# A two-layer mixture-of-experts kernel: a later split of the shared expert's input, another order of steps where attention begins, and q and k stacked in contiguous rows

## The diff under test

In the tail, the split of the next part's input stands behind both up products of a part and no longer behind the first. The lists of first steps are ordered in another way and are shorter: what is left out of them falls back to the order of the round. The pacing of the first gathers (`first_gots`) changes with them; gathers of batch 0 are now paced too. And the stacking of q and k uses 6 transfers of 64 source partitions for each of the two, to 16 contiguous partitions each, where it used 3 for q and 6 for k to partitions 4 apart.

```diff
@@ experts0_order
                     late = pt, i
-                    if pt >= TAIL and i == 0 and pt + 1 < NPT:
-                        yield "split_x", pt + 1
@@
-            elif nxt == TAIL:
+            elif nxt < NPT:
                 yield "split_x", nxt
@@
     PE_FIRST = (
-        (7, "x_turn", 0), (8, "matrix", 0), (11, "norm_turn", 0), (12, "qk", 0, 0), (12, "qk", 0, 1),
-        (13, "v", 0), (13, "turn_qk", 0, 0), (13, "turn_qk", 0, 1), (16, "x_turn", 1), (18, "matrix", 1),
-        (20, "scores", 0, 0, 0), (20, "scores", 0, 0, 1), (20, "scores", 0, 0, 2), (20, "tail_done", 0),
-        (20, "norm_turn", 1), (20, "scores", 0, 1, 0), (20, "qk", 1, 0), (20, "qk", 1, 1), (20, "v", 1),
-        (20, "turn_p", 0, 0, 2), (20, "scores", 0, 1, 1), (20, "turn_p", 0, 0, 0), (20, "scores", 0, 1, 2))
+        (9, "x_turn", 0), (10, "matrix", 0), (12, "norm_turn", 0), (13, "qk", 0, 0), (13, "qk", 0, 1),
+        (15, "turn_qk", 0, 0), (15, "turn_qk", 0, 1), (16, "v", 0), (17, "x_turn", 1), (18, "matrix", 1),
+        (20, "tail_done", 0), (20, "scores", 0, 0, 0), (20, "scores", 0, 0, 1), (20, "scores", 0, 0, 2),
+        (20, "norm_turn", 1), (20, "qk", 1, 0), (20, "qk", 1, 1))
     DVE_FIRST = (
-        (9, "combine", 0, 0), (10, "combine", 0, 1), (16, "casts", 0), (16, "matrix", 0), (16, "norm", 0, 0),
-        (16, "scale", 0, 0), (23, "qk", 0, 0), (23, "qk", 0, 1), (24, "values_begin", 0), (24, "combine", 1, 0),
...
+        (11, "combine", 0, 0), (13, "combine", 0, 1), (18, "casts", 0), (18, "matrix", 0), (18, "norm", 0, 0),
+        (18, "scale", 0, 0), (24, "qk", 0, 0), (24, "qk", 0, 1), (25, "combine", 1, 0), (25, "values_begin", 0),
...
     first_gots = {
-        (1, 0): (s_lin_ps, tail_unit(TAIL + 2, 0)), (1, 1): (s_lin_ps, tail_unit(TAIL + 2, 1)), (1, 2): (s_xc_ps, 1),
...
+        (0, 1): (s_lin_ps, tail_unit(TAIL, 1)), (0, 2): (s_gate_ps, tail_unit(TAIL + 1, 0)),
...
+        (0, 7): (s_down, down_at[TAIL, 1] + 1),
...
@@ stack
-        for part in range(NPART):
-            if x == 0:
-                e.dma_start(QS[b % 2][part::RSTEP, :, :].bitcast(F32),
-                            parts_qk[:, 0, part // 2, :, :].bitcast(F32)).then_inc(s_stack[0], 16)
-                continue
-            for s in range(HQ):
-                heads_ = slice(s * P // HQ, (s + 1) * P // HQ)
-                rows_ = slice(s * P // HQ + part, (s + 1) * P // HQ, RSTEP)
-                e.dma_start(KS[b % 2][rows_, s, :, :].bitcast(F32),
-                            parts_qk[heads_, 1, part % 2, :, :].bitcast(F32)).then_inc(s_stack[1], 16)
+        for s in range(HQ):
+            for part in range(NPART):
+                rows_ = slice(s * P // HQ + part * HD, s * P // HQ + (part + 1) * HD)
+                high_low = part % 2 if x else part // 2
+                dst = KS[b % 2][rows_, s, :, :] if x else QS[b % 2][rows_, :, :]
+                e.dma_start(dst.bitcast(F32), parts_qk[s * P // HQ:(s + 1) * P // HQ, x, high_low, :, :].bitcast(F32)).then_inc(
+                    s_stack[x], 16)
```

More of the change, by code:

```diff
@@ L1100, in _build @@
     NPART = 3
-    RSTEP = P // (HQ * HD)
     NPN = 2
@@ L1241, in _build @@
-    DVE_FIRST = (
-        (9, "combine", 0, 0), (10, "combine", 0, 1), (16, "casts", 0), (16, "matrix", 0), (16, "norm", 0, 0),
-        (16, "scale", 0, 0), (23, "qk", 0, 0), (23, "qk", 0, 1), (24, "values_begin", 0), (24, "combine", 1, 0),
[L1244 to L1247, removed]
+        (9, "x_turn", 0), (10, "matrix", 0), (12, "norm_turn", 0), (13, "qk", 0, 0), (13, "qk", 0, 1),
@@ new lines, in _build @@
+        (15, "turn_qk", 0, 0), (15, "turn_qk", 0, 1), (16, "v", 0), (17, "x_turn", 1), (18, "matrix", 1),
+        (20, "tail_done", 0), (20, "scores", 0, 0, 0), (20, "scores", 0, 0, 1), (20, "scores", 0, 0, 2),
+        (20, "norm_turn", 1), (20, "qk", 1, 0), (20, "qk", 1, 1))
+    DVE_FIRST = (
+        (11, "combine", 0, 0), (13, "combine", 0, 1), (18, "casts", 0), (18, "matrix", 0), (18, "norm", 0, 0),
+        (18, "scale", 0, 0), (24, "qk", 0, 0), (24, "qk", 0, 1), (25, "combine", 1, 0), (25, "values_begin", 0),
+        (27, "split", 0, 0), (27, "split", 0, 1), (28, "combine", 1, 1), (32, "matrix", 1), (32, "norm", 1, 0),
+        (32, "scale", 1, 0), (34, "tail_done", 0), (34, "row_max", 0, 0, 0),
+        (34, "row_max", 0, 0, 1), (34, "row_max", 0, 0, 2), (34, "values_begin", 1), (34, "qk", 1, 0), (34, "qk", 1, 1))
@@ L1248, in _build @@
     ACT_FIRST = (
-        (12, "x_turn", 0), (17, "norm_turn", 0), (19, "v", 0), (19, "split", 0, 0), (19, "split", 0, 1), (24, "x_turn", 1),
-        (24, "tail_done", 0), (24, "exp", 0, 0, 0), (24, "exp", 0, 0, 1), (24, "norm_turn", 1), (24, "exp", 0, 0, 2),
-        (24, "exp", 0, 1, 0), (24, "v", 1), (24, "turn_p", 0, 0, 2), (24, "turn_p", 0, 0, 0), (24, "exp", 0, 1, 1))
+        (14, "x_turn", 0), (18, "norm_turn", 0), (21, "split", 0, 0), (21, "split", 0, 1), (24, "v", 0), (24, "x_turn", 1),
@@ L1252, in _build @@
+        (24, "tail_done", 0), (24, "exp", 0, 0, 0), (24, "exp", 0, 0, 1), (24, "exp", 0, 0, 2), (24, "norm_turn", 1))
     POOL_FIRST = (
         *((0, "got", 0, t, k) for t in range(TB) for k in range(K0)), (0, "blocks", 0),
-        (0, "got", 1, 0, 0), (0, "got", 1, 0, 1), (0, "got", 1, 0, 2), (0, "norm", 0, 0), (0, "got", 1, 0, 3),
+        (0, "got", 1, 0, 0), (0, "got", 1, 0, 1), (0, "norm", 0, 0), (0, "got", 1, 0, 2), (0, "got", 1, 0, 3),
         (0, "got", 1, 1, 0), (0, "got", 1, 1, 1), (0, "got", 1, 1, 2), (0, "rows", 0), (0, "qk", 0, 0), (0, "qk", 0, 1),
-        (0, "got", 1, 1, 3), (0, "blocks", 1), (0, "norm", 1, 0), *((0, "got", 2, 0, k) for k in range(K0)),
@@ L1257, in _build @@
-        (0, "got", 2, 1, 0), (0, "got", 2, 1, 1), (0, "qk", 1, 0), (0, "qk", 1, 1), (0, "got", 2, 1, 2), (0, "got", 2, 1, 3))
+        (0, "got", 1, 1, 3), *((0, "got", 2, t, k) for t in range(TB) for k in range(K0)), (0, "norm", 1, 0), (0, "qk", 1, 0),
+        (0, "qk", 1, 1), (0, "blocks", 1))
     SP_FIRST = (
@@ L1326, in _build, with stacked @@
     N_ATTN_IN = 16 * 5
-    def stacked(x, b):
-        return 16 * NPART * (HQ if x else 1) * (b + 1)
+    def stacked(b):
+        return 16 * HQ * NPART * (b + 1)
     def wait_routed(e):
@@ L1412, in _build @@
     first_gots = {
-        (1, 0): (s_lin_ps, tail_unit(TAIL + 2, 0)), (1, 1): (s_lin_ps, tail_unit(TAIL + 2, 1)), (1, 2): (s_xc_ps, 1),
[L1414 to L1417, removed]
+        (0, 1): (s_lin_ps, tail_unit(TAIL, 1)), (0, 2): (s_gate_ps, tail_unit(TAIL + 1, 0)),
+        (0, 3): (s_lin_ps, tail_unit(TAIL + 1, 0)), (0, 4): (s_gate_ps, tail_unit(TAIL + 1, 1)),
+        (0, 5): (s_lin_ps, tail_unit(TAIL + 1, 1)), (0, 6): (s_down, down_at[TAIL, 0] + 1),
+        (0, 7): (s_down, down_at[TAIL, 1] + 1),
+        (1, 0): (s_down, down_at[TAIL + 1, 0] + 1), (1, 1): (s_down, down_at[TAIL + 1, 1] + 1),
+        (1, 2): (s_lin_ps, tail_unit(TAIL + 3, 0)), (1, 3): (s_gate_ps, tail_unit(TAIL + 3, 1)),
+        (1, 4): (s_lin_ps, tail_unit(TAIL + 3, 1)), (1, 5): (s_xn_turned, 1), (1, 6): (s_down, down_at[TAIL + 2, 0] + 1),
+        (2, 0): (s_lin_ps, tail_unit(TAIL + 4, 1)), (2, 1): (s_v_ps, 1), (2, 2): (s_down, down_at[TAIL + 3, 0] + 1),
+        (2, 3): (s_x1_turned, 2), (2, 4): (s_xc_ps, 2), (2, 5): (s_down, down_at[TAIL + 4, 0] + 1),
+        (2, 6): (s_down, down_at[TAIL + 4, 1] + 1)}
     def pool_attn(e):
@@ L1478, in pe_scores @@
             for x in range(2):
-                e.wait_ge(s_stack[x], stacked(x, b))
+                e.wait_ge(s_stack[x], stacked(b))
         if G >= 1:
@@ L1648, in act_attn @@
                 if b >= 1:
-                    e.wait_ge(s_stack[d[0]], stacked(d[0], b - 1))
+                    e.wait_ge(s_stack[d[0]], stacked(b - 1))
                 e.activation(parts_qk[:, d[0], 0, :, :], bank2(light_bank["turn_qk", b, d]), ACT.Copy).then_inc(s_qk_hi, 1)
```

## The program it belongs to

```python
# layer 0
out = einsum('ech,ehd->ecd', silu(xe @ w1) * (xe @ w3), w2) * buf_w
z = jax.nn.silu(xf @ sw1) * (xf @ sw3) @ sw2          # the shared expert, all 4096 tokens
x = x + (y + z)                                       # y: the experts' results, added per token
# layer 1
x1 = einsum('bti,bio->bto', x, W[cat_ids]) + b        # one matrix for each batch
h = layernorm(x1)
q, k, v = split(h @ Wqkv)                             # 16 heads of 16
q, k = rope(q), rope(k)
scores = einsum('bqhd,bkhd->bhqk', q, k) / sqrt(hd)
probs = softmax(where(causal, scores, -1e9))
x1 = x1 + (probs @ v) @ Wproj
...
x = x + x1 + moe(layernorm(x1))                       # 8 experts, top 2
```

## Where the time went without the edit

| | |
|---|---|
| time, median of 3 runs | 1519.43 us (1516.48 to 1522.14) |
| profiled execution | 1516.48 us, span 1514.7 us |
| PE busy (matmul) | 1400.1 us, 92% |
| DVE busy | 1061.0 us, 70% |
| ACT busy | 898.6 us, 59% |
| POOL busy | 651.7 us, 43% |
| hardware queue of transfers | 119.89 MB, 24.4% of 16 engines |

### One profiled run, no edit

The page is one execution under the profiler, slowest core; times in us unless marked ns, Lnnn a source line. Parts: engine busy times, 40 slices in busy tenths (PEclk is TensorE's granted clock), DMA queues, the critical chain, the costliest instruction groups (busy, mean ns, idle before and its releaser), DMA issues.

```text
span 1514.7 us, 26339 instructions
## 1 busy us (share of the span) xinstructions
PE 1400.1 (92%) x9265; PEld 1191.5 (79%) x9265; DVE 1061.0 (70%) x2514; ACT 898.6 (59%) x2092; POOL 651.7 (43%) x624
## 2 busy tenths in 40 slices
PE   7987899999999999889999999998829999999997
PEld 5765799999999997667786776776618888888886
DVE  2998577777777776678897887885436676666654
ACT  5775355555555553368887887888626455465452
POOL 0221344444344414555556566653444435445333
PEclk9997899999999999999999999999759999999999
DMA  5431156666665634334354454342422443234212
GB/s 172 126 99 37 60 153 171 171 178 176 171 185 172 171 102 124 94 125 134 112 157 114 117 142 120 104 141 71 126 71 71 92 103 94 39 98 100 40 22 29
DMA packets 133587, 173.53 MB, mean 115 GB/s; under 512 B 20725, under 2 KB 105536, under 8 KB 133456
## 3 DMA queue, kind: packets, MB, share of 16 engines
q1 hardware_dynamic: 105296, 119.89, 24.4%
q0 software_dynamic: 28160, 51.96, 17.1%
HBM read 107.28 MB, written 42.08 MB: 99 GB/s over the span
## 4 chain that ended last, share of the span: by engine, by line
PE 47%; issue 4%; ACT 2%; POOL 1%; another core or an unknown queue 1%; DVE 1%; DMA 1%; POOLq 0%; ACTq 0%; DVEq 0%
PE banks L941 12%; PE banks L1981 8%; PE banks L1469 5%; PE banks L1512 4%; PE banks L1983 4%; PE banks L1565 3%; PE banks L451 2%; PE banks L1525 2%; PE banks L1486 1%; PE banks L1527 1%; PE banks L1957 1%; PE banks L1596 1%; PE banks L1579 1%; PE banks L1493 1%
## 5 line engine op out<-in xcount | busy, mean ns | idle before, releaser
L941 PE MATMUL banks<-hi_x,hi_w 128*128 128x320 f32 (+1 forms) x832 | 289.3, 348 | 9.5 <-DVE hidden L976 4.8
L941 PE MATMUL banks<-lo_x,hi_w 128*128 128x320 f32 (+1 forms) x832 | 287.4, 345 | 0.0
L941 PE MATMUL banks<-hi_x,lo_w 128*128 128x320 f32 (+1 forms) x832 | 287.1, 345 | 0.0
L882 POOL DMA_INDIRECT xe<-pooled,idx x160 | 159.4, 997 | 233.3 <-DVE hidden L976 104.0
L1616 ACT ACTIVATE PN<-banks,smax 128x256 f32<-128x256 f32 (+1 forms) x512 | 180.2, 441 | 12.9 <-DVE smax L1722 12.9
L1442 POOL DMA_INDIRECT got<-done,slot x128 | 125.8, 983 | 139.2 <-DVE smax L1722 70.6
L1981 PE MATMUL banks<-down_w,hi_h 128*128 128x512 f32 x512 | 184.1, 402 | 0.0
L1942 POOL DMA_INDIRECT out<-X,tab x64 | 100.2, 1565 | 187.1 <-DVE X L2046 157.6
L941 PEld LDWEIGHTS banks<-hi_x,hi_w 128*128 128x128 f32 x832 | 159.6, 192 | 24.5 <-issue 8.5
L941 PEld LDWEIGHTS banks<-hi_x,lo_w 128*128 128x128 f32 x832 | 159.2, 191 | 13.6
L941 PEld LDWEIGHTS banks<-lo_x,hi_w 128*128 128x128 f32 x832 | 159.6, 192 | 12.1
(11 more groups left out here) (194 smaller groups left out, 3302.8 us busy)
## 6 DMA issues: line engine op xcount, KB each, us to landing
w<-in_L_ffn_w SPq DMA_DIRECT2D x96, 256.0 KB
done<-res SPq DMA_DIRECT2D x31, 640.0 KB
BIG<-in_L_ffn_W SPq DMA_DIRECT2D x16, 1024.0 KB
QS<-parts_qk SPq DMA_DIRECT2D x48, 256.0 KB
KS<-parts_qk SPq DMA_DIRECT2D x96, 128.0 KB
mask<-in_c_masks SPq DMA_DIRECT2D x16, 257.0 KB, 2.9
pooled<-XF SPq DMA_DIRECT2D x16, 256.0 KB, 3.3
WS<-in_L_cond_W SPq DMA_DIRECT2D x16, 256.0 KB
```

Of the source, the lines that this page charges most:

```text
L882: e.indirect_dma_start(xe[:, n % NXE, i, :], None, pooled, bass.IndirectOffsetOnAxis(ap=idx0[:, n * NS0 + i:n * NS0 + i + 1], axis=0)).the ...
L941: last = e.matmul(o, a[i], b[j], start=start and k == 0, stop=stop and k == 2, skip_group_check=True)
```

## Timing with the edit

Change in run time: +0.6%.

The changed kernel takes 1525.41 us (median of 8 runs, 1523.96 to 1529.37), the kernel before 1516.93 us in 8 runs beside it: the ratio is 1.006 (95% interval 1.0045 to 1.0076), and the medians differ by 8.5 us. The profiled execution took 1527.55 us, with a span of 1525.8 us. The profiled execution of the kernel before (1516.48 us) is among its fast ones (up to 1522.14 us here, up to 1526 beside the experiments), so that the two spans differ by 11.1 us, more than the medians.

A forecast was written before the change was run, and what follows sets the result against it. TensorE was taken as the limit, busy 383.20 of 400 us in the attention rounds, with only the hand-over able to move. Terms: -2.8 + 3.0 + 1 + 1.5 + 4 - 2 + 1 = about +6 us, giving 1525 us, from 1517 to 1536.

The forecast's parts named there:

- Removed, 2.8 us of waiting for X: Hand-over: the transpose of the first batch asked for X too early; two places later X is ready, saving 2.8 us.
- Added, 3.0 us for the split behind both products: After the first shared part of the tail, no down product hides the later split: about 3.0 us of idle TensorE.
- The 1 us for the later parts: Later shared parts of the tail: a down product of about 2.9 us covers the split; 0.3 us each for three.
- The step that waits for the last sum into X (tail_done) ahead of the first scores, 1.5 us: Behind the tail: tail_done now stands ahead of the first scores, adding 1.5 us.
- The transpose of q and k waits for the rotation, 4 us: Behind the tail: fewer steps stand between the qk product and its transpose, which waits about 4 us for the rotation.
- The wait of 4.6 us for the split q and k (parts_qk), expected to go in part (2 us): Behind the tail, at a later step: 4.6 us of waiting, of which 2 us were expected to go.
- The slower clock, 1 us: Hand-over: an idle start at the lower clock costs 1 us more.
- The stacking, nothing: Rounds: 12 transfers instead of 9, 0.6 us more issue each; some 14 us before the scores, so no effect expected.
- slow transfers as a way to 1540 us through every round: Rounds: if narrower rows make transfers several times slower, every round pays 1 to 2 us, 1540 us or more.

## Review

### Why the prediction was right, and where its steps missed

The prediction was 1525 us, within 1517 to 1536, and the kernel takes 1525.41 us against 1516.93. That the number was met to half a microsecond is in part luck: a sum of about 6 us was added to 1519.43 us, the median of 3 runs of the kernel before, where the difference is 8.5 us to the 1516.93 us of 8 runs. It gave 0.55 to no difference and 0.38 to a slower kernel; the difference is small, but the interval of the ratio (1.0045 to 1.0076) leaves out 1. The place was right: the loss is in the hand-over from the shared expert's tail to attention (from the first product of the tail to the first residual of batch 0), which is 9.2 us longer, and the 400 us of attention rounds are unchanged (383.62 us of TensorE against 383.20).

The main cause is the new order of the first steps. The kernel before took 1520.3 to 1520.6 us in the runs beside the following ones, and the ratios are to these. With only the order put back the changed kernel took 1522.61 us, a ratio of 1.0012 instead of 1.006; with only the order changed the kernel before took 1523.72 us (1.0029). The main place in the order is two steps, which were moved together and not one by one. TensorE's first scores now stand behind the step that waits for the last sum into X, and GpSimd's power for the layer norm of batch 1 stands behind gathers that wait for the last down product. Down product, gather, power, scale, sum, scores ran one after the other, and TensorE waited 5.5 us. With these two steps moved back and the rest of the new order kept the kernel took 1517.43 us, a ratio of 0.9969 against 1.0029.

In the full change this chain has company. The stacking transfers to contiguous partitions are slow, and land at 636.95 us, 2.4 us behind the chain, so that TensorE waited 7.6 us. Spreading the rows to 4 apart alone left the ratio at 1.006; moving the two steps alone left it at 1.0056; both together gave 1.0027. Ahead of the first scores each chain hid the other: they came 2.1, 1.0 and 5.2 us nearer to the start of the tail. What keeps the kernel with both cures 8.8 us behind the one with the new order and the two steps moved back alone (0.9969) is not shown; the late split and the 12 transfers are what they differ by, and the late split alone cost 2.0 us. With the old order the same slow transfers cost 0.9 us of waiting, since the stacking there began some 14 us before TensorE was ready for the scores (615.58 to 629.4 us), against 9.9 us in the changed kernel (619.40 to 629.32).

Term by term:

- Removed, 2.8 us of waiting for X: right, the wait is gone.
- Added, 3.0 us for the split behind both products: right, 2.7 us of idle time. The 1 us for the later parts was not there: no other wait for a split shows in the changed kernel. With the late split alone there was a second wait, of 0.8 us, and a ratio of 1.0013.
- The step that waits for the last sum into X (tail_done) ahead of the first scores, 1.5 us: the term that was most mis-sized. With the order alone changed TensorE waited 5.5 us there. The prediction did not follow what that sum stands behind: VectorE's scale, GpSimd's power, and the paced gathers.
- The transpose of q and k waits for the rotation, 4 us: nearly right, 3.3 us. The wait of 4.6 us for the split q and k (parts_qk), expected to go in part (2 us), went whole. Not in the sum were the normed input of batch 1, for which TensorE waited 3.5 us instead of 1.2, and the exponentials, whose wait of 2.4 us went.
- The slower clock, 1 us: too small, 2.2 us on nearly the same matmuls (99.17 against 96.96 us).
- The stacking, nothing: right for the rounds, wrong for batch 0, where TensorE waited 7.6 us for the rows of k. The argument (14 us between the last issue and the first scores that need the rows) was made for the rounds and not for the hand-over, where the last of the 12 transfers was issued at 627.46 us and TensorE stood ready 1.9 us later, at 629.32. The prediction had named slow transfers as a way to 1540 us through every round; they were slow, and no round paid.

So the sum of 6 us came near the measured 8.5 with two misses, tail_done and the stacking, that overlapped and were partly made up for by the wait that went. That they nearly balanced is luck.

### What to carry to other kernels

When a wait is moved ahead of other work on the critical engine, follow what releases it back through every queue: an instruction with nothing to wait for is late if it stands in an in-order queue behind one that is paced for another reason. Two chains that end close together at one wait, here 2.4 us apart, hide each other, so that mending either shows little; the second name in the list of waits appears only once the first is cut. Slack read in the steady rounds need not hold in the first one.

### What the runs showed of the hardware

Where a transfer's partitions lie sets how long it occupies the transfer engines. All 12 stacking transfers of a batch move 128 KB from 64 partitions to 16. In the full window from their first issue to the first scores, to contiguous rows (the changed kernel), and with the rows 4 apart and the two steps moved back:

```profile
619.40:636.97 17.57, 9.91 (x69) 9.33 (x70) 9.30 (x20) 1.83 (x3) 9.02 (x9) 0.93 0.94 153
```
```profile
619.43:630.26 10.83, 9.93 (x70) 9.34 (x70) 8.29 (x19) 1.83 (x3) 1.50 (x2) 1.00 0.44 148
```

The engines were busy for 0.94 of 17.57 us in one and 0.44 of 10.83 us in the other, and over the rounds the share is 0.67 against 0.46, with no loss of time in the rounds. The Trainium skill, in "SBUF — State Buffer", section "Door 1: The DMA port swizzle", says that the ports a range of partitions reaches limit the rate: partitions 0 to 15 reach 4 ports and gave 104 GB/s, 0 to 31 and 0 to 63 reach 8 and gave 189 to 196. A transfer's 16 contiguous rows are such a short range, and its rows 4 apart lie over 64 partitions. By that page an estimate for the 1.57 MB of a batch is 15 us on 4 ports and 8 us on 8. The trace agrees in size for the contiguous rows, with 17.6 us beside gathers. The 10.8 us of the spread rows are no measure of the second rate, since the last of the 12 was issued only 8.9 us after the first; they landed within 2 us of that, the contiguous ones 9.5 us after their last issue (627.46 us).

The lower clock lengthens the work behind some waits. In the 9 us from the first scores the changed kernel's clock was at the lower of its two levels, 0.50, which is 1.2 GHz, after the wait of 7.6 us:

```profile
636.97:646.00 9.03, 5.55 (x14) 3.25 (x15) 2.98 (x5) 4.79 (x11) 0.00 (x0) 0.50 0.25 67
```

and the eight matmuls of the qk product of batch 1 took 5.95 us, where those of batch 0 took 3.60 at full clock:

```profile
607.61 3.60 PE L1561 MATMUL banks<-wqkv,hT 128*128 128x512 f32 x8
...
643.63 5.95 PE L1561 MATMUL banks<-wqkv,hT 128*128 128x512 f32 x8 [3.48 <-ACT hT L1640]
...
653.76 3.62 PE L1465 MATMUL banks<-wqkv,hT 128*128 128x256 f32 x8
```

The kernel before paid for this product too, behind waits of 2.4 and 1.2 us; it was the value product behind it (3.62 us in the changed kernel) that it had at full clock:

```profile
637.56 6.47 PE L1565 MATMUL banks<-wqkv,hT 128*128 128x512 f32 x8 [1.22 <-ACT hT L1644]
643.87 1.89 PE L1469 MATMUL banks<-wqkv,hT 128*128 128x256 f32 x8
```

What a wait costs in this way is not fixed: behind the same wait of 2.7 us after the first part of the tail the clock in 580 to 584 us was 1.00 in the changed kernel and 0.59 with the two steps moved back, and with only the order put back the qk product of batch 1, behind 1.9 and 1.2 us of waiting, took 3.67 us at 1.00.
